# Exponential stages of a six-stage graph network: the store of each result tile issued by ScalarE behind the result instead of by SyncE an iteration later

## The diff under test

The store of a result tile moves from SyncE's program to the end of ScalarE's last part of an iteration, in both exponential stages. SyncE stored graph c-4 in iteration c; ScalarE stores graph c-3 in iteration c, after a wait for the event of that result (y of VectorE in the first stage, its own o in the second). The tiles, the addresses and the semaphores that the transfers raise stay the same.

```diff
     def sync(sp, K, c):
-        result, event = (o, "o") if closing else (y, "y")
         if is_live(K, c + 4):
...
             sp.dma_start(res[:, sl], tile_of(res_src, K, c + 1)).then_inc(S(f"residual{sl}"), 16)
-        if is_live(K, c - 4):
-            sp.wait_ge(S(event), T(event, K, c - 4))
-            sp.dma_start(tile_of(dst, K, c - 4), result[:, c % 2]).then_inc(S(f"stored{c % 2}"), 16)
...
             act.activation(o[:, (c - 3) % 2], y[:, (c - 3) % 2], ACT.Identity, bias=col(c - 3, NMR2),
                            scale=col(c - 3, RSTD2)).then_inc(S("o"), 1)
+        if is_live(K, c - 3):
+            result, event = (o, "o") if closing else (y, "y")
+            act.wait_ge(S(event), T(event, K, c - 3))
+            act.dma_start(tile_of(dst, K, c - 3), result[:, (c - 3) % 2]).then_inc(S(f"stored{(c - 3) % 2}"), 16)
```

## The computation

```python
def layer_norm(z, a, b, eps=0.001):
    mu, sigma = mean(z, -1), std(z, -1, ddof=1)
    return (z - mu) / (sigma + eps) * a + b

x_in = h
for l in range(2):                                        # the two exponential stages
    u_left  = einsum('bih,bjh->bij', h, h @ W_left[l].T)  / sqrt(384)
    u_right = einsum('bih,bjh->bij', h, h @ W_right[l].T) / sqrt(384)
    u = u_left * triu(adj, 0) + u_right * swapaxes(triu(adj, 1), 1, 2)
    e = exp(u) * adj
    attention = e / (sum(e, axis=2, keepdims=True) + 1e-10)
    h = relu(layer_norm(attention @ (h @ W_lin[l].T + b_lin[l]), ln_a[l], ln_b[l]))
x = plain_layernorm(x_in + h)                             # closes the second stage
```

## The kernel as it stood

| what | value |
|---|---|
| time, median of 3 runs | 2914.23 us (2911.36 to 2921.01) |
| profiled execution: its own time, its span | 2911.34 us, 2909.6 us |
| busy share of the span | PE 97%, DVE 79%, POOL 72%, ACT 57% |
| steady part of the first exponential stage, 1200 to 1500 us | of 300.00 us: PE 298.86, ACT 134.45, POOL 221.77, DVE 208.22 busy |
| steady part of the second exponential stage, 1640 to 1960 us | of 320.00 us: PE 307.62, ACT 164.08, POOL 265.23, DVE 252.57 busy |
| DVE waits for a DMA of x there, 1640 to 1960 us | 13.3 us in 24 waits, the longest 0.9 us |
| waits of SyncE's queue (SPq) for another engine | 1200 to 1500 us: 6.6 us in 11; 1640 to 1960 us: none listed |

### Profiler output for the unedited kernel

The page is one execution under the profiler, slowest core; times in us unless marked ns, Lnnn a source line. Parts: engine busy times, 40 slices in busy tenths (PEclk is TensorE's granted clock), DMA queues, the critical chain, the costliest instruction groups (busy, mean ns, idle before and its releaser), DMA issues. The chain is left out here.

```text
span 2909.6 us, 74709 instructions
## 1 busy us (share of the span) xinstructions
PE 2815.5 (97%) x20096; PEld 2663.3 (92%) x20096; DVE 2293.9 (79%) x8607; ACT 1668.6 (57%) x4603; POOL 2095.5 (72%) x3054
## 2 busy tenths in 40 slices
PE   8999998999999999999999999998999999999997
PEld 7999997889999989999998899998999999999997
DVE  6888886889999986776677877777777777888887
ACT  5555555788888884444444555554544444555554
POOL 5877775666776666777777888886766666777776
PEclk9999998999999999999999999999999999999999
DMA  6334342322233224333335444443322223333332
GB/s 157 93 94 95 95 96 66 83 72 69 68 72 72 70 65 97 80 79 78 76 78 127 97 100 100 100 100 96 78 67 66 66 66 78 93 94 94 94 95 71
DMA packets 840087, 250.04 MB, mean 86 GB/s; under 512 B 704906, under 2 KB 837796, under 8 KB 839844
## 3 DMA queue, kind: packets, MB, share of 16 engines
q1 hardware_dynamic: 839972, 248.69, 36.5%
HBM read 172.99 MB, written 75.50 MB: 85 GB/s over the span
## 5 line engine op out<-in xcount | busy, mean ns | idle before, releaser
L420 PE MATMUL bank<-even_hi 128*128 128x384 f32 (+1 forms) x1152 | 421.5, 366 | 16.2 <-POOL even_lo L638 15.2
L422 PE MATMUL bank<-even_hi,even_lo 128*128 128x384 f32 (+1 forms) x1152 | 411.3, 357 | 0.0
L421 PE MATMUL bank<-even_lo,even_hi 128*128 128x384 f32 (+1 forms) x1152 | 411.2, 357 | 0.0
L1355 ACT ACTIVATE e_attn<-a_attn,hs_attn 128x128 f32<-128x128 f32 x768 | 297.4, 393 | 0.6 <-DVE hs_attn L1457 0.6
L1418 POOL TENSOR_TENSOR e_attn<-e_attn,hs_attn 128x384 f32<-128x384 f32 x256 | 204.1, 828 | 120.9 <-DVE hs_attn L1446 120.9
L420 PEld LDWEIGHTS bank<-even_hi 128*128 128x128 f32 x1152 | 217.4, 189 | 40.0 <-issue 15.8
L422 PEld LDWEIGHTS bank<-even_hi,even_lo 128*128 128x128 f32 x1152 | 217.1, 188 | 16.8
L421 PEld LDWEIGHTS bank<-even_lo,even_hi 128*128 128x128 f32 x1152 | 217.6, 189 | 5.5
L420 PE MATMUL bank<-last_hi 128*128 128x384 f32 (+1 forms) x576 | 209.8, 364 | 0.0
L421 PE MATMUL bank<-last_lo,last_hi 128*128 128x384 f32 (+1 forms) x576 | 204.9, 356 | 0.0
L422 PE MATMUL bank<-last_hi,last_lo 128*128 128x384 f32 (+1 forms) x576 | 204.6, 355 | 0.0
(11 more groups left out here) (249 smaller groups left out, 10941.6 us busy)
## 6 DMA issues: line engine op xcount, KB each, us to landing
x<-scratch SPq DMA_DIRECT2D x1280, 48.0 KB, 2.3
scratch<-o SPq DMA_DIRECT2D x192, 192.0 KB, 2.3
res<-scratch SPq DMA_DIRECT2D x192, 192.0 KB, 2.4
adj<-adj SPq DMA_DIRECT2D x384, 64.0 KB, 1.9
scratch<-y SPq DMA_DIRECT2D x128, 192.0 KB, 1.9
x<-x SPq DMA_DIRECT2D x256, 48.0 KB, 2.3
res<-x SPq DMA_DIRECT2D x64, 192.0 KB, 2.4
out<-o SPq DMA_DIRECT2D x64, 192.0 KB, 1.9
```

Source lines behind the costliest of these rows:

```text
L420: pe.matmul(out, lhs[0], rhs[0], start=first, stop=False)
L421: pe.matmul(out, lhs[0], rhs[1], start=False, stop=False)
L422: return pe.matmul(out, lhs[1], rhs[0], start=False, stop=last)
L1355: last = act.activation(e[:, c % 2, i], a[:, i], ACT.Exp, bias=hs[:, c % 2, NM, i:i + 1], accum_out=hs[:, c % 2, ES, i:i + 1])
```

## Expected

The prediction took SyncE's issuing rate to bound the second exponential stage and TensorE the first, which gains nothing. A gain of 29 us less 9 us given back on ScalarE is 20 us: 2894 us, range 2882 to 2909.

## Measured

Run time stayed within half a per cent, up by 0.39%.

The kernel with the change takes 2923.64 us (2922.1 to 2934.37, 18 runs) against 2912.43 us (2909.9 to 2921.74, 18 runs) for the kernel before: ratio 1.0039, 95% interval 1.0029 to 1.0049. It is slower, by about 11 us. The forecast was 2894 us, in a range of 2882 to 2909.

The account below looks back on a forecast made before the run.

Parts of the forecast that it names:

- the second stage was bound by SyncE's issuing rate: Second exponential stage: SyncE's queue goes from one group of x loads to the next in 7.03 us, packed; VectorE waits 24 times.
- worth up to 0.46 us per graph over 64 graphs, 29 us: Second stage: SyncE's iteration falls from 7.18 to about 6.56 us, below TensorE's 6.72, gaining at most 29 us.
- ScalarE pays about 0.6 us per issue: ScalarE takes on each store at SyncE's price of an issue; about a third of the gain, 9 us, is given back.
- the push would be soaked up by idle time elsewhere: The pushed-back copy of gh is mostly absorbed by ScalarE's later idle time, as it is busy 164 of 320 us.
- The strongest other side: Issue above 0.6 us; pushed work reaches TensorE, 0.3 us for each of 128 graphs: about 2932 us; chance of slower 0.07.

## Review

### Why the prediction was wrong

The change made the kernel slower by 0.39% (ratio 1.0039, 1.0029 to 1.0049), and nearly all of it, 11.3 us, is lost in the second exponential stage. The main cause is the wait for a result that ScalarE has just made itself: with the store of the graph before in that place, and no such wait, the second stage took 445.3 us, and with the wait alone put back ahead of that store 466.9 us, as with the change (467.1; 455.8 before). The wait keeps the store's issue from running beside the computation, so both stand one after the other on ScalarE, and with every second graph a copy (gh) that TensorE needs is pushed back.

- **That the second stage was bound by SyncE's issuing rate: right for the part from about graph 22 on.** Before, results came 13.6 us apart per pair from graph 8 to graph 22, and then 14.31. Up to there the queue lived on a lead from the overlap of the stages: x of graph 13 had landed 7.0 us before VectorE took it, x of graph 22 2.0 us, and from graph 29 on, which is taken in the iteration that finishes graph 22, 0.1 us. The queue's iterations from then on took 7.02 to 7.31 us, 7.15 in the mean; the 7.03 us that the forecast showed is one of the shortest. With the store taken off SyncE and issued by ScalarE while it computes the next result, the stage kept 13.69 to its steady end, and the kernel was faster: ratio 0.9963 (0.9946 to 0.9980).
- **That this was worth up to 0.46 us per graph over 64 graphs, 29 us: too much.** The relief measured 10.5 us (455.8 less 445.3). The stage's own pace without SyncE's bound is 6.84 us per graph (13.69 / 2), not the 6.72 of the first stage, and the bound held for some 34 graphs: 34 x (7.15 - 6.84) is 10.5 us. I had taken the rate of SyncE's own instructions for that of the whole stage, and the first stage's pace for a floor the second can reach.
- **That ScalarE pays about 0.6 us per issue and its later idle time soaks most of it up, a third of the gain, 9 us, given back: this is the step that failed.** It gave back about 22 us (467.1 less 445.3), twice the relief. I priced the issue as SyncE's and treated it as a block of time like any other. In this kernel an issue that has nothing to wait for costs ScalarE nearly nothing: put behind the same o (ScalarE's result tile of the second stage) but storing the result before, it ran from 0.21 us after the start of o and was over when o ended. With the wait for o ahead of the issue, ScalarE's next copy, gh, came 0.64 to 0.92 us behind o in even iterations, where it had followed at once. The same wait put ahead of the issue of an old store gave the change's stage to 0.2 us (466.9 us), and put behind the issue gave 451.6 us. So of the 22 us about 6 are the wait, with the loop's branch that it holds back every fourth graph, and 15 the issue that it holds back.
- **That the push would be soaked up by idle time elsewhere: wrong, as a mean busy share can't show it.** ScalarE is busy half of the stage (159.21 of 320 us after), but its idle time comes too late: in an even iteration before, 0.20 us between its two copies gh and 1.14 us behind the second. What is late ahead of that is on TensorE's path: the copy gh, VectorE's remainder gl of it, the result y, the second gl, the product that reads it; and the second gl had ended only 0.22 us ahead of that product. TensorE's wait for gl rose from 4.7 us in 13 waits to 11.9 in 22 per 320 us; with the result before stored in that place it had none. Against that kernel, four steady graphs take 1.67 us longer with the change, and the matmuls that read gh and gl, from start to start, 1.6 us of it.
- **The strongest other side named the right mechanism, in too many places.** It had pushed copies reach TensorE every second graph in both stages. In the first stage no result is made by ScalarE; in its steady part the issue began 2.7 us or more behind the end of VectorE's y and ran inside a running ACTIVATE of 0.67 us, and that stage changed by 1.4 us at most (427.3 to 428.7); with the stores moved in that stage alone the second stage stayed at 456.4 us.
- **The earlier store itself is no cause.** With the store as late as before and only the wait put back, the loss was the same.

The Trainium skill, page "Perfetto Trace Analysis", section "DVE / Act Engine Instruction (TENSOR_ADD, Activation, etc)", draws sequencer, wait queue and engine as separate actors, the sequencer being ready for the next instruction before this one runs. The trace agrees: the issue began 0.21 us into o's 0.71 us. The Trainium skill, page "DMA: Bandwidth & Descriptors", section "Issuing engines are not separate DMA queues", says that issuing from several engines saves only the time of initiating, usually small beside the transfer. What is saved is as it says; but here that time set the pace of a stage, and 0.62 us of it per graph was worth 10.5 us where the issue was well placed.

### What to carry to other kernels

Before a store moves to a computing engine, look whether it must wait for that engine's own last instruction: if so, issue the result before it there instead (an iteration later cost nothing here, with two slots for the results), so that issuing runs beside computing. A queue that issues without a gap was the bound here, but only once its lead was used up: size its relief by the pace that the same stage shows while the queue still has a lead. And ask of a push not how idle the engine is on average, but whether idle time stands between the push and the next work that another engine waits for.

### What the runs showed of the hardware

- A store of 128x384 floats costs ScalarE 0.34 to 0.38 us of issuing, but that time overlaps a running ACTIVATE of 0.71 us completely when nothing holds the issue. A wait for that ACTIVATE's own event opens a gap of 0.10 to 0.4 us ahead of the next copy where nothing is issued behind it, and of 0.64 to 0.92 us where a store is; the larger gap of each pair stands where a loop body begins. Without the wait, with an older store issued beside the ACTIVATE, the copy came 0.0 and 0.20 us behind it.
- VectorE's write of y took 1.27 us in a delayed even iteration and 0.55 us in such an iteration before; its median over the stage rose from 550 to 800 ns with the change. It then ran at another time relative to GpSimd's work, beside the remainders xTl and eTl instead of the masks. That one slows the other was not tested, and the longer y explains at most about 0.3 of the 0.64 us that TensorE waited there.
